# Transposes of P and turns of x ahead of the projections in TensorE's slot

**Profiler page.** How to read it: one execution, slowest core, us unless ns; L and a number is a source line. 1 busy time by engine, 2 the same in 40 slices (tenths; PEclk the granted TensorE clock), 3 DMA queues, 4 the chain that set the end, 5 groups by cost and what they waited for, 6 DMA issues and landing times.

```text
span 1055.7 us, 19003 instructions
## 1 busy us (share of the span) xinstructions
PE 1023.2 (97%) x5796; PEld 818.6 (78%) x5796; DVE 734.8 (70%) x2069; ACT 580.1 (55%) x1616; POOL 658.8 (62%) x586
## 2 busy tenths in 40 slices
PE   8889999999999689999999999999999999999998
PEld 7567777777777568888888888878888888888887
DVE  7668788788788777566697656777656769555544
ACT  3688988888899634443454443354344444444331
POOL 2475665666687577757497667566755659675630
PEclk9989999999999899999999999999999999999999
DMA  9112232222332224231145121117221114321102
GB/s 344 36 32 82 79 95 79 73 88 80 120 92 91 90 78 142 60 100 41 41 129 190 40 81 61 61 51 233 68 76 58 46 55 154 106 60 61 41 20 80
DMA packets 77970, 92.69 MB, mean 88 GB/s; under 512 B 5296, under 2 KB 42672, under 8 KB 77872
## 3 DMA queue, kind: packets, MB, share of 16 engines
q1 hardware_dynamic: 77440, 91.51, 27.2%
q10 hardware_dynamic: 432, 0.01, 0.0%
HBM read 74.72 MB, written 16.78 MB: 87 GB/s over the span
## 4 chain that ended last, share of the span: by engine, by line
PE 80%; DVE 6%; issue 6%; POOL 5%; ACT 2%; DMA 0%; POOLq 0%; DVEq 0%; ACTq 0%
PE bank L570 24%; PE bank L572 24%; PE bank L571 23%; POOL sc L1384 4%; PE bank L628 3%; PE bank L596 2%; PE bank L617 2%; ACT sc L845 2%; PE bank L637 2%; DVE sc L1184 1%; POOL res L1371 1%; DVE xn L1066 1%; PE bank L645 1%; DVE xT_lo L1078 1%; DVE stats L1056 0%
## 5 line engine op out<-in xcount | busy, mean ns | idle before, releaser
L1243 DVE TENSOR_TENSOR res<-bank,res 128x512 f32<-128x512 f32 x256 | 175.7, 688 | 158.8 <-PE bank L572 155.9
L1384 POOL TENSOR_TENSOR sc<-sc,row_inv 128x512 f32<-128x512 f32 x128 | 140.9, 1102 | 117.9 <-DVE row_inv L1173 117.4
L929 ACT ACTIVATE part<-bank,b_col 128x512 f32<-128x512 f32 x128 | 88.1, 688 | 211.8 <-PE bank L572 211.7
L845 ACT ACTIVATE sc<-sc,neg_max 128x128 f32<-128x128 f32 x512 | 198.3, 394 | 5.3 <-DVE neg_max L1184 5.3
L570 PE MATMUL bank<-w_hi,h_lo 128*128 128x512 f32 x512 | 199.7, 390 | 1.5 <-DVE res L1243 1.5
L572 PE MATMUL bank<-w_hi,h_hi 128*128 128x512 f32 x512 | 199.4, 389 | 0.0
L571 PE MATMUL bank<-w_lo,h_hi 128*128 128x512 f32 x512 | 199.2, 389 | 0.0
L570 PE MATMUL bank<-op_hi,a_lo 128*128 128x512 f32 x448 | 177.8, 397 | 2.4 <-DVE op_lo L1101 2.2
L572 PE MATMUL bank<-op_hi,a_hi 128*128 128x512 f32 x448 | 175.3, 391 | 0.0
L571 PE MATMUL bank<-op_lo,a_hi 128*128 128x512 f32 x448 | 175.2, 391 | 0.0
L1413 POOL TENSOR_TENSOR a_lo<-a_raw,a_hi 128x512 fp32r<-128x512 f32 x64 | 74.3, 1166 | 141.3 <-ACT a_hi L882 141.2
(11 more groups left out here) (80 smaller groups left out, 1865.8 us busy)
## 6 DMA issues: line engine op xcount, KB each, us to landing
a_raw<-in_w SPq DMA_DIRECT2D x64, 256.0 KB, 3.2
w_raw<-in_w SPq DMA_DIRECT2D x32, 512.0 KB, 3.5
xn<-in_x SPq DMA_DIRECT2D x32, 256.0 KB, 2.7
res<-in_x SPq DMA_DIRECT2D x32, 256.0 KB, 2.7
x_between<-res SPq DMA_DIRECT2D x32, 256.0 KB, 2.1
xn<-x_between SPq DMA_DIRECT2D x32, 256.0 KB, 3.4
res<-x_between SPq DMA_DIRECT2D x32, 256.0 KB, 3.8
out<-res SPq DMA_DIRECT2D x32, 256.0 KB, 2.6
```

What stands on the lines that cost most here:

```text
L845: last = act.activation(sc[:, n, t, :], sc[:, n, t, :], ACT.Exp, bias=neg_max[:, n, t:t + 1], scale=-1.0, accum_out=row_sum[:, n, t:t + 1])
L929: act.activation(part[k][:], UP_BANK[X][:, :], ACT.Relu if k == 3 else ACT.Identity, bias=b1_col[:, m:m + 1]).then_inc(lifted, 1)
L1243: dve.tensor_tensor(res_of(t), ACC_BANK[t % 4][:, :], res_of(t), ALU.add).then_inc(added, 1)
L1384: pool.tensor_tensor(sc[:, n], sc[:, n], row_inv[:, n, :].unsqueeze(2).to_broadcast([P, 4, KEYS]), ALU.mult).then_inc(scaled, 1)
```

**Old kernel.**

- median of three runs: 1056.71 us (1056.41 to 1059.11)
- profiled execution, its own time: 1057.45 us
- its span in the trace: 1055.7 us
- TensorE matmul busy: 1023.2 us (97%)
- VectorE busy: 734.8 us (70%)
- ScalarE busy: 580.1 us (55%)
- GpSimd busy: 658.8 us (62%)
- mean granted clock of TensorE: 0.992 of full speed

**Computes.**

```python
def xattn(q, k, v, mask):
    qh, kh, vh = heads(q, Wq, bq), heads(k, Wk, bk), heads(v, Wv, bv)
    scores = einsum('bhqd,bhkd->bhqk', qh, kh) / sqrt(DK)
    scores = where(mask == 0, -1e9, scores)
    out = einsum('bhqk,bhkd->bhqd', softmax(scores), vh)
    return out.transpose(0, 2, 1, 3).reshape(b, -1, H * DK) @ Wo.T + bo
x = x + xattn(layernorm(x), ctx, ctx, mask)
x = x + relu(layernorm(x) @ W1 + b1) @ W2 + b2
```

**Modification.** In each slot the transposes of P and the turn of x stand directly behind the scores, in front of the slot's projections; in the first block they also stand in front of the products for K and V. P times V stays at the end of the slot. The orders of the other engines stay.

```diff
                         scores(blk, c)
+                    if not (blk.first and u < LAG):
+                        turn(blk, u)
+                    if u in X_SLOTS:
+                        t = X_SLOTS[u]
+                        if blk.first and u == min(X_SLOTS):
+                            pe.wait_ge(v_ready, B)
+                        x_turn(ring(blk, "x", t), t, blk.x_no(t) + 1)
                     for kind, which, k0, k1 in STEPS[u]:
...
                         v_product(0)
                         v_product(1)
-                    if not (blk.first and u < LAG):
-                        turn(blk, u)
-                    if u in X_SLOTS:
-                        t = X_SLOTS[u]
-                        if blk.first and u == min(X_SLOTS):
-                            pe.wait_ge(v_ready, B)
-                        x_turn(ring(blk, "x", t), t, blk.x_no(t) + 1)
                     if blk.pv(u):
```

**Outcome.** Change in run time: +0.79%.

| | before | after |
|---|---|---|
| median | 1056.71 us | 1065.36 us (1064.3 to 1066.66) |
| ratio to before, 95% interval | | 1.0079 [1.0065, 1.0094] |
| span of the profiled execution | 1055.7 us | 1063.9 us |
| TensorE matmul busy | 1023.2 us | 1025.1 us |
| mean granted clock of TensorE | 0.992 | 0.995 |

The account below looks back on a forecast made before the run. TensorE was taken to set the pace, with the work on every engine unchanged. Terms of 11.7 - 4 + 2 gave about 9 to 10 us more than before: 1066 us, range 1055 to 1076.

Parts of the forecast that it names:

- The wait in slot 10: Last turn of x, waiting for VectorE's xT_lo: wait grows from 0.52 to about 2.0 us as 1.46 us of projection moves.
- The number of blocks: Slot 10's added 1.46 us counted over eight blocks, 11.7 us, less up to 0.5 us a block, 4 us in all.
- The turns of P two slots behind new scores: Attention loop: these turns come close to their scaled P; 2 us allowed for them and the first block's wait for V.
- The other side: VectorE's queue follows earlier turns by the full 1.46 us, 5.1 and 2.8 us waits vanish: about 1049 us; faster 0.17.

**Why the prediction was right, and where its sum was not.**

The forecast was 1066 us, slower, with a range of 1055 to 1076; measured were 1065.36 us. The direction, the mechanism and the total held. Two terms of the sum were mis-sized, one too high and one too low, and a gain in the feed-forward layer that was not forecast came on top, so that the total comes within 1 us is in part luck.

The main cause of the slowdown: behind a P times V product VectorE works through a fixed queue, and two turns wait for what comes out of it, the turn of x in slot 10 for xT_lo and the turn of P in slot 2, by way of GpSimd's scaling, for the inverse of the row sums. The change took a projection of TensorE's work out of the way between the product and the turn, while VectorE's queue takes about as long as ever. With the turn of x in slot 10 alone put back behind its projection the kernel took 1057.96 us, 1.0009 of before; with the turns of slots 2 and 3 put back as well 1053.13 us.

- **The wait in slot 10, right.** The prediction named the turn of x in slot 10 as the worst place and said that its wait for xT_lo would grow by the projection's 1.46 us, from about 0.5 to 2.0 us, less up to 0.5 us because earlier turns let ScalarE and with it VectorE start sooner. The turn was 0.70 us late before and 1.53 us after, and the turn of P in front of it another 0.12 us. The way of VectorE from the product's end to the end of xT_lo was indeed 0.47 us shorter (6.43 for 6.90 us): before, VectorE had waited 1.29 us for ScalarE's exponentials and came 0.59 us late to the product; after, it stands ready when the product ends. When 0.87 us of statistics were taken out of that queue, with TensorE's order untouched, the listed wait fell from 1.3 to 0.5 us and the kernel took 1060.15 us.
- **The number of blocks, too high.** The term was counted eight times, 11.7 us less 4. The waits of TensorE list xT_lo six times in the loop, after the change as before it. Six times 0.83 + 0.12 is 5.7 us; from the product of slot 7 to that of slot 11, the stretch with slot 10 in it, the six blocks took 5.4 us more in all, where 7.7 were forecast.
- **The turns of P two slots behind new scores, mis-sized.** The prediction said that they "come close to their scaled P" and allowed 2 us for them and for the first block together; it was about 4.1 us. In slots 2 and 3 they came late by 0.38 and 0.40 us in a block: the first waits for GpSimd's scaling, the second for ScalarE, whose copy of the first comes behind that of a query projection. From the product of slot 15 to that of slot 3 of the next block, the stretch with these two slots in it, it took 3.4 us more than before over six blocks. In one of the six it was only 0.03 us more, as the kernel before had a wait of 1.3 us for scaled P of its own there. The product of slot 7 in the second block starts 0.7 us later, at a granted clock of 0.96 from 40 to 80 us for 0.91 before, so the first block's own cost may be higher. With these slots alone put back, six blocks took 5.1 us less than after the change, since that stretch then took 1.6 us less than even before it.
- **What made up for it.** The last P times V product starts 9.7 us later (383.2 for 373.5 us): 5.4, 3.4 and 0.7 us as above, 0.2 us less in the rest of the loop and 0.4 us more in the last block. The span grew by 8.2 us only. The other 1.5 us came back in the feed-forward layer, where one wait of TensorE for a sum in `res` (1.5 us before) did not occur after the change. It is there again, with 1.8 us, with both places put back, where attention ended earlier than before the change, and in none of the other three kernels tried, where it ended later; its cause was not tested. Nothing in the change aims at this, and the prediction did not have it.
- **The other side, not seen.** The prediction's strongest way to a faster kernel was that VectorE's queue follows the earlier turns in full. It followed by 0.47 us of 1.46. Yet the order as such is worth something: with the turns of slots 2 and 3 and the turn of x in slot 10 left as they were and the other turns in front, the kernel was faster than before, 0.9956 [0.9943, 0.9969].

The page "TensorE: Matmul & The Clock Gate" of the Trainium skill, in its section on the array's architecture, has ScalarE and VectorE work strictly first in, first out. The traces agree: xT_hi and xT_lo stood behind the masks, maxima and statistics of their queue although their input came from the turn that started at 219.62 us, over two microseconds before VectorE took it up with xT_hi at 221.98 us. With the statistics moved behind them the listed wait for xT_lo fell from 1.31 to 0.46 us. The Trainium skill's "Perfetto Trace Analysis" advises, under Optimization Strategies, to work on the engine that keeps the matmul engine waiting; here 0.87 us a block moved on VectorE, which was busy for 69% of the span, gave 5.2 us.

**What to carry to other kernels.**

When one engine's order is turned round inside a repeating slot, add up for every pair of producer and consumer how much of its own work lies between them before and after, and set it against the time that the other engines' queues need in between; most sums only rotate, and the few that shrink (here those that begin at a product late in the slot and end at a turn early in it) decide the time. Look for the exceptions one by one: moving 16 of 20 groups and leaving four where they were turned 0.8% slower into 0.4% faster. A wait that a reorder exposes can also be cured in the queue of the engine waited for, by moving what nobody needs yet behind what is needed.

**What the runs showed of the hardware.**

The idle time listed in front of a matmul is shorter than the delay: the turn of P in slot 2 is listed with 0.21 us and starts 0.38 us late by the starts of its neighbours, the turn of x in slot 10 with 1.31 and 1.53 us. The Trainium skill's "Perfetto Trace Analysis" says, under Tensor Engine Instruction, that the profiler estimates the end of a matmul; the start times give the better sum, and two starts of the same group one block apart, 40.80 and 42.38 us, the best one. The releaser named can be off as well: the wait of slot 2 was listed under ScalarE's copy, which ended at 115.19 us, while the program waits there for GpSimd's scaling, which ended at 115.08 us.

The granted clock of TensorE in the first block differed from trace to trace, 0.91 before the change, 0.96 after it and 0.87 with slots 2 and 3 put back, all from 40 to 80 us, while it was 1.00 from 80 to 320 us in all of them. So what a change costs in a block is read where the clock is the same; the whole time mixes it with what the clock did.
